# A graph kernel: in-degrees rooted later, layer-1 lists loaded later, wider layer-0 rows, no bias products

### What does this kernel compute?

```python
def layer0(f, w, src, dst):                  # ten steps
    for _ in range(10):
        up = maximum(f[dst] - f[src], 0) * sqrt(w)[:, None]
        f = f + maximum(segment_max(up, src, num_segments=n), 0)
    return f

def layer1(feat, edgeFeat, weight, bias, src, dst):
    out_deg = maximum(segment_sum(ones, src), 1)
    in_deg = maximum(segment_sum(ones, dst), 1)
    msg = (feat * out_deg[:, None] ** -0.5)[src] + edgeFeat
    rst = segment_sum(msg, dst) @ weight
    return rst * in_deg[:, None] ** -0.5 + bias

x = layernorm(x + layer0(x, edge_weight, src, dst))
x = layernorm(x + layer1(x, edge_attr_32, weight, bias, src, dst))
```

### What was edited?

- `in_deg` is rooted by ACT after the eighth of the 14 stores of edge rows, no longer ahead of the first. SP stores it to `degp_d` behind the bounces, just ahead of the tails of the edge rows. POOL waits for that store ahead of its first edge rows.
- The three lists for layer 1 are loaded behind the ninth publish of BR, no longer ahead of AR's first.
- A row of `x1_d` has 65 values (`XW`): features plus bias, features, inverse root of the out-degree. `norm_steps` and `finish` write the first part by one more operation. The messages read the second part, `add_sums` the first, so that the bias is in it.
- The products of ones and bias are gone from `sum_windows`, with their two tiles, the operations of DVE that filled them, and PE's wait for these.
- The general path keeps its own rows in `gx1_d` (not executed here).

```diff
     AW = C + 1
+
+    XW = 2 * C + 1
...
-    x1_d = scratch("x1_d", [2 * N, AW], F32)
+    x1_d = scratch("x1_d", [2 * N, XW], F32)
...
-        got = [last.take([GE, AW]) for _ in range(2)]
+        got = [last.take([GE, XW]) for _ in range(2)]
...
-            sp.wait_ge(s_degr, 1)
-            sp.dma_start(degp_d.rearrange("(p c) -> p c", c=SIDE), in_deg).then_inc(s_degp, 16)
             sp.wait_ge(s_offs, 1)
...
+            sp.wait_ge(s_degr, 1)
+            sp.dma_start(degp_d.rearrange("(p c) -> p c", c=SIDE), in_deg).then_inc(s_degp, 16)
             sp.wait_ge(s_rec4, 1)
...
             for it in range(HIST):
                 ahead += 1
                 publish(BR, it)
+
+            sp.wait_ge(s_free, 1)
+            sp.wait_ge(s_degp, 16)
+            sp.wait_ge(s_order, 16)
+            in_groups = "(g p c) -> p g c"
+            sp.dma_start(src_g, srcp_d.rearrange(in_groups, g=NGE, p=P)).then_inc(s_order, 16)
+            sp.dma_start(dst_g, dstp_d[HALO:HALO + ROWS].rearrange(in_groups, g=NGE, p=P)).then_inc(s_order, 16)
+            sp.dma_start(deg_g, degp_d[0:ROWS].rearrange(in_groups, g=NGE, p=P)).then_inc(s_order, 16)
...
             for h in range(2):
                 pool.wait_ge(s_hstored[h], NG // 2 * 16)
+            pool.wait_ge(s_degp, 16)
             pool.wait_ge(s_index, 1)
...
                     nc.gpsimd.indirect_dma_start(
                         x1_d[0:N], bass.IndirectOffsetOnAxis(ap=rec[:, c, 66:67].bitcast(I32), axis=0),
-                        rec[:, c, C:2 * C + 1], None, bounds_check=N - 1, oob_is_err=False).then_inc(s_putd, 16)
+                        rec[:, c, 0:XW], None, bounds_check=N - 1, oob_is_err=False).then_inc(s_putd, 16)
...
-            act.wait_ge(s_degv, 1)
-            nc.scalar.activation(in_deg, in_deg, ACT.Sqrt).then_inc(s_degr, 1)
...
             for g in range(NG):
                 h = g % 2
                 act.wait_ge(s_hland[h], (g // 2 + 1) * 2 * GC * 16)
                  act.dma_start(rec_d.rearrange("(p c) f -> p c f", p=P)[:, g * GC:(g + 1) * GC, 0:2 * C],
                               hidden[h]).then_inc(s_hstored[h], 16)
+                if g == NG // 2:
+                    act.wait_ge(s_degv, 1)
+                    nc.scalar.activation(in_deg, in_deg, ACT.Sqrt).then_inc(s_degr, 1)
...
-                    nc.tensor.matmul(ps_sum[h][:, cols], one_row[0:1], bias_row[0:1, cols], start=True, stop=False)
                     for k in range(WINDOW):
                         mm = nc.tensor.matmul(ps_sum[h][:, cols], which[n % 2][:, b * WINDOW + k],
-                                              spread[n % 2][:, b * WINDOW + k], start=False, stop=k == WINDOW - 1)
+                                              spread[n % 2][:, b * WINDOW + k], start=k == 0, stop=k == WINDOW - 1)
...
                 step(V.tensor_tensor(x0, y, bc(stat[1], 0, n), ALU.mult))
+                step(V.tensor_tensor(rec_cols(COL0[k], COL0[k] + n, 0, C), x0,
+                                     bias_b[:].unsqueeze(1).to_broadcast([P, n, C]), ALU.add))
...
-                    step(V.tensor_tensor(target, u["y"][0:np_], bc(u["rstd"]), ALU.mult))
+                    step(V.tensor_tensor(target[:, :, C:2 * C], u["y"][0:np_], bc(u["rstd"]), ALU.mult))
+                    step(V.tensor_tensor(target[:, :, 0:C], target[:, :, C:2 * C],
+                                         bias_b[0:np_].unsqueeze(1).to_broadcast([np_, DROWS, C]), ALU.add))
...
-            done.inc(V.memset(zeros, 0.0))
-            done.inc(V.memset(one_row, 1.0))
-            step(V.tensor_copy(bias_row[0:1].rearrange("p (r f) -> p r f", f=C),
-                               bias_b[0:1].unsqueeze(1).to_broadcast([1, DROWS, C])))
+            step(V.memset(zeros, 0.0))
...
-                step(V.tensor_tensor(msg[h], got[h][:, :, 0:C], got[h][:, :, C:AW].to_broadcast([P, GE, C]), ALU.mult))
+                step(V.tensor_tensor(msg[h], got[h][:, :, C:2 * C], got[h][:, :, 2 * C:XW].to_broadcast([P, GE, C]), ALU.mult))
```

More of the change, by code:

```diff
@@ L147, in resnorm_gnn @@
     gtab_d = scratch("gtab_d", [N, C], F32)
+    gx1_d = scratch("gx1_d", [N, AW], F32)
     with ExitStack() as ctx:
@@ L289, in resnorm_gnn @@
         g_o = g_val.rearrange("p a b -> p (a b)")[:, 0:GR * AW].rearrange("p (a b) -> p a b", b=AW)
+        g_wide = g_val.rearrange("p a b -> p (a b)")[:, GR * AW:GR * (AW + XW)].rearrange("p (a b) -> p a b", b=XW)
         assert GT * GP * GR == N
@@ L319, in resnorm_gnn @@
         zeros = last.take([4 * ZW])
-        bias_row = last.take([DROWS * C])
-        one_row = last.take([P])
         def dense_tiles(start, h, shapes):
@@ L335, in resnorm_gnn @@
         for h in range(2):
-            t, end1 = dense_tiles(HB_AT, h, {**norm_shapes, "o": [DROWS, AW]})
+            t, end1 = dense_tiles(HB_AT, h, {**norm_shapes, "o": [DROWS, XW]})
             d1.append(t)
@@ L339, in resnorm_gnn @@
         for h in range(4):
-            t, end2 = dense_tiles(last.at, h, {**norm_shapes, "x": [DROWS, AW], "f": [DROWS, C]})
+            t, end2 = dense_tiles(last.at, h, {**norm_shapes, "x": [DROWS, XW], "f": [DROWS, C]})
             d2.append(t)
@@ L633, in _ @@
                              gtab_d[bass.ds(i * (GP * GR), GP * GR), :].rearrange("(p r) f -> p (r f)", r=GR)))
-                    request((x1_d[bass.ds(i * (GP * GR) + N, GP * GR), :].rearrange("(p r) f -> p (r f)", r=GR),
+                    request((gx1_d[bass.ds(i * (GP * GR), GP * GR), :].rearrange("(p r) f -> p (r f)", r=GR),
                              g_o[0:GP].rearrange("p a b -> p (a b)")))
@@ L813, in _ @@
                         c.leave(start, ITERATIONS)
-                general_rows(moved, (g_len.unsqueeze(2), g_put, x1_d.rearrange("n (f o) -> (n f) o", o=1), 2 * N * AW, True))
+                general_rows(moved, (g_len.unsqueeze(2), g_put, gx1_d.rearrange("n (f o) -> (n f) o", o=1), N * AW, True))
                 for q in quarters:
@@ L817, in _ @@
                 for q in quarters:
-                    general_rows(moved, (g_rows[0], g_src[:, q], x1_d, 2 * N, False),
+                    general_rows(moved, (g_rows[0], g_src[:, q], gx1_d, N, False),
                                  (g_rows[1][:, :, 0:C], g_edge[:, q], edge_attr, E, False))
@@ L1616, in _ @@
                 gstep(V.tensor_scalar(g_tmp[0], g_put, float(1 << 23), float(1 << 23), ALU.is_ge, ALU.mult))
-                put_at(float(AW), float(N * AW + C))
+                put_at(float(AW), float(C))
                 settle()
@@ L1644, in _ @@
                 put_at(1.0, 0.0)
-                gstep(V.tensor_scalar(g_src, g_src, float(N), None, ALU.add))
                 gstep(V.tensor_scalar(g_edge, g_edge, float(E - 1), None, ALU.min))
@@ L1660, in _ @@
                 gstep(V.memset(e_idx[:], ROWS - 1))
+                gstep(V.memset(offs_i[:], 0))
                 gstep(V.memset(g_place, 131071))
                 transfer()
+                gstep(V.memset(g_wide[0:GP], 0.0))
+                v.wait_ge(s_weights, 80)
                 settle()
@@ L1670, in _ @@
                         gstep(V.tensor_tensor(g_o[0:GP, :, 0:C], g_o[0:GP, :, 0:C], g_x[0:GP], ALU.add))
+                    gstep(V.tensor_tensor(g_wide[0:GP, :, 0:C], g_o[0:GP, :, 0:C],
+                                          bias_b[0:GP].unsqueeze(1).to_broadcast([GP, GR, C]), ALU.add))
                     transfer()
@@ L1680, in _ @@
             v.sem_inc(s_free, 1)
+            v.wait_ge(s_weights, 80)
             for h in range(2):
-                step(V.memset(d1[h]["o"][:, :, C:AW], 1.0))
+                step(V.memset(d1[h]["o"][:, :, 2 * C:XW], 1.0))
             v.sem_inc(s_go1, 1)
@@ L1781, in x_blocks @@
                     step(V.tensor_scalar(u["y"][0:np_], u["y"][0:np_], 2.0, None, ALU.mult))
-                    parts.append(norm_steps(u, np_, u["o"][0:np_, :, 0:C], n * 2 + (h + 1)))
+                    parts.append(norm_steps(u, np_, u["o"][0:np_], n * 2 + (h + 1)))
                     parts[-1][0]()
```

17 lines of the change are left out of this document (2 added, 15 removed).

### What did one profiled run look like?

One profiled execution on the slowest core, in us unless ns is written; L12 is line 12 of the kernel. 1 busy time (PEld: TensorE's weight loads), 2 busy tenths in 40 slices (PEclk: granted clock), 3 DMA queues, 4 the chain that ended last, 5 costly groups with the idle time before them and its releaser, 6 DMA issues.

```text
span 4260.2 us, 16905 instructions
## 1 busy us (share of the span) xinstructions
PE 574.3 (13%) x2498; PEld 464.8 (11%) x2498; DVE 2188.9 (51%) x4166; ACT 113.1 (3%) x203; POOL 3014.1 (71%) x2859
## 2 busy tenths in 40 slices
PE   1100000001000000000000000000000002776778
PEld 1000000000000000000000000000000001565666
DVE  9878889797010441543366743127202801655666
ACT  0000000000000000000000000001000000000000
POOL 7467777777677757777777777777777377777630
PEclk9999999999999999999999999999999997555555
DMA  1031121291222561322231101101111102334322
GB/s 27 8 58 21 21 34 21 49 29 21 42 26 44 111 119 15 91 64 65 59 88 31 30 9 30 29 15 27 27 30 38 38 21 49 76 82 95 84 70 67
DMA packets 451228, 198.28 MB, mean 47 GB/s; under 512 B 335516, under 2 KB 419790, under 8 KB 449962
## 3 DMA queue, kind: packets, MB, share of 16 engines
q1 hardware_dynamic: 267344, 82.68, 10.0%
q0 software_dynamic: 93200, 62.81, 9.7%
q10 hardware_dynamic: 90570, 51.69, 5.4%
HBM read 113.68 MB, written 92.83 MB: 48 GB/s over the span
## 4 chain that ended last, share of the span: by engine, by line
POOL 53%; issue 18%; PE 11%; DVE 11%; DMA 4%; SPq 1%; POOLq 1%; DVEq 0%; ACT 0%
POOL arena L838 18%; POOL arena L771 16%; POOL x_d L851 7%; PE ps_all L1100 7%; POOL arena L829 6%; PE ps_all L1098 3%; POOL arena L846 3%; DMA hist_d<-arena 2%; POOL arena L897 2%; DVE arena L1165 1%; DVE arena L1167 1%; DVE arena L1166 1%; DVE ps_all L1697 1%; DVE ps_all L1700 1%; DVE arena L1704 1%
## 5 line engine op out<-in xcount | busy, mean ns | idle before, releaser
L771 POOL DMA_INDIRECT arena<-in_x_dram,arena x784 | 818.2, 1044 | 313.2 <-issue 246.6
L838 POOL DMA_INDIRECT arena<-tab_d,arena x783 | 817.2, 1044 | 268.6 <-issue 238.2
L1697 DVE TENSOR_TENSOR ps_all<-arena 128x288 f32<-128x288 f32 (+8 forms) x110 | 126.5, 1150 | 1014.5 <-DMA arena<-tab_d,arena 610.7
L829 POOL DMA_INDIRECT arena<-rec_d,e_idx x434 | 481.1, 1109 | 150.6 <-issue 134.7
L897 POOL DMA_INDIRECT arena<-x_d,arena x392 | 430.2, 1097 | 163.3 <-issue 122.4
L851 POOL DMA_INDIRECT x_d<-arena x323 | 324.2, 1004 | 149.9 <-issue 98.1
L1076 PE MATMUL ps_all<-ident,arena 128*128 128x128 f32 x98 | 23.9, 422 | 2529.7 <-DVEq L1878 2529.7
L1100 PE MATMUL ps_all<-arena 128*128 128x128 f32 x1176 | 314.6, 438 | 0.0
L1076 PEld LDWEIGHTS ps_all<-ident,arena 128*128 128x128 f32 x98 | 20.7, 229 | 2530.6 <-issue 2496.5
L1100 PEld LDWEIGHTS ps_all<-arena 128*128 128x128 f32 x1176 | 258.1, 317 | 42.8 <-issue 41.5
L1036 PE MATMUL ps_all<-ident,arena 128*128 128x128 f32 x236 | 63.7, 432 | 841.0 <-DVEq L1182 841.0
(11 more groups left out here) (239 smaller groups left out, 1619.7 us busy)
## 6 DMA issues: line engine op xcount, KB each, us to landing
x_d<-arena ACTq DMA_DIRECT2D x48, 264.0 KB, 2.2
arena<-x_d SPq DMA_DIRECT2D x48, 264.0 KB, 3.2
arena<-in_x_dram,arena POOLq DMA_INDIRECT x784
rec_d<-arena ACTq DMA_DIRECT2D x14, 896.0 KB, 9.6
arena<-tab_d,arena POOLq DMA_INDIRECT x783
arena<-in_x_dram ACTq DMA_DIRECT2D x48, 256.0 KB, 3.0
out_dram<-arena ACTq DMA_DIRECT2D x48, 256.0 KB, 2.3
tab_d<-arena SPq DMA_DIRECT2D x9, 1120.0 KB, 4.4
```

Of the source, the lines that this page charges most:

```text
L771: nc.gpsimd.indirect_dma_start(hidden[h][:, c, a * C:(a + 1) * C], None, x, bass.IndirectOffsetOnAxis(ap=gx[:, a, g * GC + c:g * GC + c + ...
L829: nc.gpsimd.indirect_dma_start(rec[:, c, :], None, rec_d, bass.IndirectOffsetOnAxis(ap=e_idx[:, c:c + 1], axis=0), bounds_check=ROWS - 1, ...
L838: nc.gpsimd.indirect_dma_start(rec[:, c, 0:C], None, tab_d[it], read_index(c), bounds_check=P * HC - 1, oob_is_err=False).then_inc(s_round ...
L1697: done.inc(V.tensor_tensor(rise(n, at), ends_of(col, n, at), own[:, 0:n, :], ALU.subtract))
```

### What were the times without the change?

| | us |
|---|---|
| three timed runs | 4266.88, 4273.64, 4273.64 (median 4273.64) |
| the profiled execution, its own time | 4261.99 |
| its span in the trace | 4260.2 |
| busy in the span: POOL | 3014.1 |
| busy in the span: DVE | 2188.9 |
| busy in the span: PE | 574.3 |
| busy in the span: ACT | 113.1 |

### What did the forecast say?

The prediction took one serial chain as the bound, POOL for over half, PE pacing the last stage; -56 + 0 + 14 - 53 = -95 gave 4167 us, forecast as 4172 since timed runs lie higher; range 4115 to 4228.

### Did it help?

The edit saved 3.1% of the run time.

| | us | ratio to before |
|---|---|---|
| before, median of 4 runs | 4273.64 (4266.88 to 4275.08) | |
| after, median of 4 runs | 4140.16 (4138.84 to 4144.70) | 0.9693 [0.9676, 0.9709] |
| profiled execution before, its span | 4261.99, 4260.2 | |
| profiled execution after, its span | 4139.38, 4137.6 | |

The change is worth 3.1%; the spans differ by 122.6 us where the sum had 95. (The medians differ by 133.5 us: the profiled execution before is faster than the timed ones.) The table cuts the spans at the first gather of edge rows from `rec_d`, the first and the last gather of the rounds, and the first gather of layer 1; the last stage ends with the span.

What follows compares the result with a forecast made beforehand.

Steps and rivals of the forecast that it cites:

- Root, -56: First stage: rooting in-degrees midway removes POOL's 60.65 us wait before the third group of gathers; gain 56 us.
- What is late next?: First stage, after the root's move: sort ends at 1058, last gather moves from 1134 to 1078, POOL still ends last.
- Lists, 0: Loading layer 1's three lists in the rounds, behind BR's ninth publish, costs nothing: 0 (-1 to +1) us.
- Wide rows on DVE, +14: Rounds and finishes: DVE's added operations for 65-value rows hold up POOL or lengthen the path; +14 us (9 to 33).
- Transfers of 260 bytes, 0: POOL's 323 puts and 392 gathers move 260 bytes instead of 132 at the same issue price; 0 us.
- the slower rival: Indirect transfers of 260 bytes hold POOL longer, making the kernel slower than before; at 0.4 us each 4356 us; chance 0.03.
- Layer 1, -53: Last stage: no bias products on PE gains 66 us, doubled x1 rows cost 13; -53 us (-66 to -24).
- the 6.3 us of a sum: Last stage: PE sums a superblock without bias products in four blocks of 1.58 us, 6.3 us.
- -66: Last stage: gain from dropping the bias products, -50 over ten turns, -5 for the eleventh, -11 for the end.
- The +13 for windows that land later: Last stage: larger x1 loads make windows land 0.95 us later in 13 turns, +13 us; bounds 0 and +42.
- the clock rises: Rival, last stage: without one-row products PE runs at 2.4 GHz and POOL bounds next; 4125 us; chance 0.21.
- POOL still ahead: Last stage, sign of being right: turns of about 40 and 48 us, with POOL's gathers still ahead of DVE.

Runs made afterwards that it cites:

- experiment 9: Changed kernel with the store of the record tails held back until the row store of the twelfth group has landed; 4135.66 us, ratio 0.9679.
- experiment 7: Changed kernel with layer 1's three list loads put back ahead of AR's first publish; 4143.81 us, ratio 0.9691.
- experiment 2: Changed kernel with layer-0 result rows cut back to 33 values and the bias left out of the output; 4119.17 us, ratio 0.9637.
- experiment 1: Kernel before with only the in-degree root moved behind the eighth store, and SP's store and POOL's wait for it moved too; 4224.28 us, ratio 0.9881.
- Experiment 10: Changed kernel with all window loads of a turn put ahead of that turn's message store; 4124.29 us, ratio 0.9648.
- experiment 3: Changed kernel with four one-row products of ones with zeros put back per superblock, one heading each block of sums; 4234.39 us, ratio 0.9905.

### Why the prediction came out near, and where it failed

4172 was 32 us too high; the time lies in the range of 4115 to 4228, which had been made wide for a faster clock. For the largest term the forecast had the path right and the clock wrong. The forecast's own range, 4140 to 4200, doesn't follow from the bounds that it names: those of -53 and +14 give 4154 to 4220, so the forecast's terms do not reach the measured 4140.

**Root, -56: mis-sized, -49.** The hole, the rate of 1.346 us beside the sort and the end behind the sort held: without the 7 us of the drawn-out gap the last gather (1083.5) would start at 1076, where 1078 was forecast. "What is late next?" was asked of the sort alone. The root's new place moved POOL's gaps of every second group (842.92 and 993.09 before), so that one lies at 940.65, in the stretch in which the tails' store (from 861 us, 50190 packets between 850 and 960) fills the DMA engines, and experiment 9 takes the 7 us back by moving that store.

**Lists, 0: right**, by experiment 7.

**Wide rows on DVE, +14: right in sum** (10.6 and 3.9 between the spans, 17.7 by experiment 2). The 49 additions cost up to 0.19 us each and not 0.1; the finishes are the 5 to 9 that remain, of 9. The Trainium skill, "SBUF — State Buffer", "Who interferes with whom", calls the ports that DVE and POOL share an exclusive lock, from which the prediction took the whole 0.69 us of each operation. The trace agrees for a part of the operations only: 11 of 49 made a gather 0.51 us longer, 36 none.

**Transfers of 260 bytes, 0: right.** The medians are the same, and the slower rival is dead.

**Layer 1, -53: the path was right; the step "with the clock of PE at 1.2 GHz throughout" failed, and the 6.3 us of a sum was too long.** The sum took the bias products' 2.88 us out of a superblock's 9.2, left the windows' products at their 1.58 us a block, and let DVE set the pace at 7.77. DVE does set it. But where the clock is at 0.50, the sums of a superblock without one-row products take 5.46 us (3867.24, and eleven more that lie at 0.50 as a whole): beside one-row products the others had been slower at the same clock. And the clock rose: sums at 1.00 take 2.92, the products with the weights 1.73 instead of 3.0.

How the 87 us divide between these two no run shows by itself. An estimate, by the prediction's own replay: with 5.46 for 6.3 the eleven turns and the end are 0.84 us shorter each, so -66 becomes -76, and -68 with the 8.4 for later windows. The 19 that remain (25 by experiment 1) are near what the clock gives back at the end of a turn: a last sum of 4.54 (3892.94) for 5.46 and products of 1.73 for 3.0 are 2.2 us, in eleven turns 24. So most of the gain is that PE left the path, as forecast, and the clock added some 20 us. The one-row products had needed both to hold DVE up: 9.2 us a superblock at 0.50 is more than 7.77, 5.1 at 1.00 or 6.8 with all rows at 0.50 is not. The +13 for windows that land later was near: 8.4 by experiment 2, bounds 0 and 42.

**The rival "the clock rises" was the case that came**, in part: 0.59 to 0.74 in stretches of 40 us from 3530 on. It had 0.21, because of the row that showed PE busy and at 0.50. That row was read as "work doesn't raise the clock here", but the stretch held one-row products all through, so it could not speak for a stretch without them. The other row, 0.76 between 3884 and 3892, was read as work at a higher clock, but PE was busy for 0.76 of those 8 us; the work at 1.00 lay just before it (3878.50 to 3883.00). The Trainium skill, "TensorE: Matmul & The Clock Gate", Part 1, has sustained matmul work release the throttle and idleness bring it back. The turn at 3863 agrees: the clock fell while PE stood idle and rose after sums. The one-row kernel disagrees, at 0.50 through 30 us without a pause. What differs between these runs is the rows of the products. That rival's price, 4125, took POOL's 36.3 us a group as the next bound, and there it was too low: beside DVE's work the 28 gathers take 560 / 14 = 40.0 us.

**"POOL still ahead" and "DVE sets the pace"** held by 2 us a turn only: DVE's turn is 41.8 (the same ten turns in 418 us), POOL's group 40.0. The two kinds of turn come at some 37.5 and 45 to 47 us, where 40 and 48 were forecast. Experiment 10 removes 8 to 9 us of DVE's wait per turn and gains 16 us in all (19 by the ratios).

### What carries over to other kernels?

Before a small product is moved off TensorE to save its time, look at the granted clock of the whole stretch: here, with products over 1 or 32 rows, four in sixteen, the full ones beside them ran at 1.2 GHz most of the time and were slower even at the same clock, and padding with zeros to 128 rows gave back nearly all that removing them did, without the wider rows elsewhere. A stretch can only speak against a cause if the cause is absent from it. And when a stage is moved in time, ask what it will now meet, on the DMA engines too, not only which engine ends last.

### What did the runs show of the hardware?

- Four products in sixteen over 1 row or over 32 rows: granted clock 0.52 and 0.53 (3710 to 3790). None, or four over 128 rows: 0.73 and 0.76, with PE busy 36 of 80 us. One one-row product in thirteen: 0.68. The values between 0.50 and 1.00 are means of these two levels.
- A block of sums of one product over 1 or 32 rows and three over 128: 2.30 us at 0.50, 1.28 at 1.00. With all four over 128 rows: 1.71 and 0.89.
- With one-row products in the sums the clock rose only in or just after PE's transposes and products with the weights, which have none (twelve times in experiment 3); once at 1.00, it stayed there for 4.5 us of sums with one-row products (the kernel before, 3878.50 to 3883.00).
- POOL stands for some 2 us every 112 gathers of the first stage; beside a store of many small packets (50190 in 110 us) the same gap takes 9 to 10 us. What it waits for, the trace doesn't name, and it wasn't settled.
- An indirect gather from `rec_d` or `x1_d` costs POOL 0.997 us (median) for 132, 260 and 272 bytes a row alike.
- A DVE operation of 0.69 us with two inputs, both in SBUF, delays a gather on POOL by 0.51 us in 11 of 49 cases and not at all in 36 (the changed kernel, L1777).
